# A vision-tower kernel: the opening of its attention phase reordered, sines and turns of its token stage in PSUM, layernorm steps of each attention sequence moved by one unit

**Profiler page.** The page is one execution under the profiler, slowest core; times in us unless marked ns, Lnnn a source line. Parts: engine busy times, 40 slices in busy tenths (PEclk is TensorE's granted clock), DMA queues, the critical chain, the costliest instruction groups (busy, mean ns, idle before and its releaser), DMA issues. The chain is left out here.

```text
span 1621.1 us, 28957 instructions
## 1 busy us (share of the span) xinstructions
PE 1414.4 (87%) x10021; PEld 1126.7 (70%) x10021; DVE 872.4 (54%) x2171; ACT 681.0 (42%) x1507; POOL 544.5 (34%) x524
## 2 busy tenths in 40 slices
PE   0888877999999999999999975868988989999998
...
PEclk9999858999999999999999996879999989999998
...
GB/s 217 1 1 1 141 386 356 1 0 0 0 0 0 0 0 0 0 0 0 0 0 0 1 1 55 209 60 42 46 26 40 39 93 105 105 106 105 112 213 146
DMA packets 71693, 105.77 MB, mean 65 GB/s; under 512 B 7824, under 2 KB 56144, under 8 KB 71360
## 3 DMA queue, kind: packets, MB, share of 16 engines
...
## 5 line engine op out<-in xcount | busy, mean ns | idle before, releaser
L940 ACT ACTIVATE prob<-scores,neg_max 128x257 f32<-128x257 f32 x256 | 119.1, 471 | 201.4 <-DVE neg_max L1024 200.9
L794 PE MATMUL bank<-qkv_input_hi,qk_weights_hi 128*128 128x256 f32 x512 | 160.9, 314 | 4.4 <-issue 2.9
L448 PE MATMUL s4d_acc<-mix,prod_re 128*128 128x128 f32 (+1 forms) x512 | 101.6, 281 | 62.9 <-DVE mix L412 41.9
L794 PE MATMUL bank<-qkv_input_hi,qk_weights_lo 128*128 128x256 f32 x512 | 145.8, 285 | 0.0
L794 PE MATMUL bank<-qkv_input_lo,qk_weights_hi 128*128 128x256 f32 x512 | 145.5, 284 | 0.0
L485 POOL TENSOR_TENSOR ln_pair<-ln_square 128x512 f32<-128x512 f32 (+2 forms) x34 | 41.9, 1232 | 298.8 <-ACT ln_square L507 298.6
L548 POOL TENSOR_TENSOR ln_out<-ln_centred,ln_inv 128x1024 f32<-128x1024 f32 (+1 forms) x17 | 38.2, 2247 | 305.0 <-PE bank L813 274.8
L448 PEld LDWEIGHTS s4d_acc<-mix,prod_re 128*128 128x128 f32 x512 | 78.7, 194 | 66.7 <-issue 41.9
L794 PEld LDWEIGHTS bank<-qkv_input_hi,qk_weights_hi 128*128 128x128 f32 x512 | 98.5, 192 | 35.1 <-issue 34.3
L1024 DVE TENSOR_REDUCE neg_max<-scores 128x2 f32<-128x514 f32 x128 | 88.2, 689 | 45.9 <-PE scores L712 44.9
L450 PE MATMUL s4d_acc<-mix,prod_im 128*128 128x128 f32 (+1 forms) x512 | 100.0, 277 | 0.0
...
...
## 6 DMA issues: line engine op xcount, KB each, us to landing
expert_rows_by_region<-zeros SPq DMA_DIRECT2D x34, 1024.0 KB, 10.7
...
gate<-in_gate POOLq DMA_DIRECT2D x4, 704.0 KB, 10.6
...
```

Of the source, the lines that this page charges most:

```text
L448: nc.tensor.matmul(out, prod_re[:, half, k].rearrange("p a b -> p (a b)"), moving, start=True, stop=False)
L794: ins = nc.tensor.matmul(proj[:, query, :], ws[:, which, k, cols], xs[:, k, :], start=(k == 0 and n == 0), stop=(k == KC - 1 and n == 2))
L940: nc.scalar.activation(prob[:, u % 2, hh, :], scores[:, u % 2, hh, 0:KEYS], ACT.Exp, bias=neg_max[:, u, hh:hh + 1], accum_out=denom[:, u, ...
```

**Timings so far.**

| | us |
|---|---|
| median of 3 runs (1625.66 to 1632.62) | 1628.49 |
| the profiled execution | 1622.99 |
| its span, first to last instruction | 1621.1 |
| PE busy in it | 1414.4 (87%) |
| DVE, ACT, POOL busy | 872.4, 681.0, 544.5 |

**Task.**

```
K = exp(w*dt*arange(512)) summed with coefficients   # token stage: 16 sequences x 256 tokens x 512 features
h = concat([cls_tok, 2*K.real], axis=1)              # 16 x 257 x 512
h = h + attention(layernorm(h))                      # 8 heads of 64, Wq Wk Wv Wo with biases
h = h + experts(layernorm(h))                        # shared expert and top 2 of 8 routed experts
```

**Patch.** In the token stage `sine` and `uround` move to PSUM; three squares of the norm and the second part of `blk` move from DVE to POOL. The class projections become rows: the class vector is held, one column wide, and the weights move 512 columns wide, four matmuls for each; ACT copies the row, and one-row matmuls turn it into columns. The layernorm of the tokens comes first on POOL, the class token's runs on DVE, PE and ACT in tiles of 1 to 4 columns; the weight splits stand between its steps. The row of V, its columns and the product with Wo stand between the projections of sequence 0. In each sequence mean and centring go from unit 4 to 5, variance and inverse root from 6 to 7, PE's two waits for `feats_stored` ahead of them go, and `weigh(b, 6)` comes ahead of `turn(b, 7)`. In the experts phase four semaphores are merged into others.

```diff
@@ -137,8 +135,14 @@
                   for s in range(2)]
+        wave_bank = ctx.enter_context(nc.psum_tensor("sines_and_turns", [P, 3, 512], F32))
+        waves_of = [wave_bank[:, s, 0:GROUP * POWERS].rearrange("p (h k) -> p h k", k=POWERS) for s in range(3)]
+        sine, uround = waves_of[0:2], waves_of[2]
...
@@ -220,6 +224,17 @@
                 log_magnitudes(1)
+                pool.wait_ge(act_par, 2)
+                nc.gpsimd.tensor_tensor(tmp[:, 2], neg_wre[:], neg_wre[:], ALU.mult).then_inc(pool_chain, 1)
+                nc.gpsimd.tensor_tensor(tmp[:, 5], w_im[:], w_im[:], ALU.mult).then_inc(pool_chain, 1)
+                pool.wait_ge(pool_chain, 2)
+                nc.gpsimd.tensor_tensor(tmp[:, 2], tmp[:, 2], tmp[:, 5], ALU.add).then_inc(pool_chain, 1)
+                pool.wait_ge(blk_spread, 4)
+                pool.wait_ge(gain_done, 4)
+                nc.gpsimd.tensor_tensor(blk[:, 1], blk_re[:], gains[1], ALU.mult).then_inc(pool_chain, 1)
+                nc.gpsimd.tensor_tensor(blk_sine[:], blk_im[:], gains[0], ALU.mult).then_inc(pool_chain, 1)
+                pool.wait_ge(pool_chain, 5)
+                nc.gpsimd.tensor_tensor(blk[:, 1], blk[:, 1], blk_sine[:], ALU.subtract).then_inc(blk_done, 1)
...
@@ -248,7 +263,7 @@
                         act.wait_ge(power_done, g - 1)
-                    nc.scalar.activation(sine[:, g % 2], u[:, g % 2], ACT.Sin, scale=-TURN,
+                    nc.scalar.activation(sine[g % 2], u[:, g % 2], ACT.Sin, scale=-TURN,
...
@@ -334,7 +349,7 @@
                     dve.wait_ge(mag_done, g + 1)
-                    nc.vector.tensor_tensor(power[:, s], sine[:, s], damp[:, s], ALU.mult).then_inc(power_done, 1)
+                    nc.vector.tensor_tensor(power[:, s], sine[s], damp[:, s], ALU.mult).then_inc(power_done, 1)
...
@@ -371,9 +386,7 @@
-                nc.vector.tensor_tensor(tmp[:, 2], neg_wre[:], neg_wre[:], ALU.mult)
-                link(nc.vector.tensor_tensor(tmp[:, 3], w_im[:], w_im[:], ALU.mult))
-                link(nc.vector.tensor_tensor(tmp[:, 2], tmp[:, 2], tmp[:, 3], ALU.add))
+                dve.wait_ge(pool_chain, 3)
...
@@ -386,13 +399,9 @@
                 nc.vector.tensor_tensor(blk[:, 0], blk[:, 0], blk_u, ALU.add).then_inc(blk_done, 1)
-                nc.vector.tensor_tensor(blk[:, 1], blk_re[:], gains[1], ALU.mult)
-                link(nc.vector.tensor_tensor(blk_sine[:], blk_im[:], gains[0], ALU.mult))
-                nc.vector.tensor_tensor(blk[:, 1], blk[:, 1], blk_sine[:], ALU.subtract).then_inc(blk_done, 1)
...
@@ -616,7 +634,13 @@
+        cls_sums = turned[:, 0, 0, 0:2]
+        cls_cols = turned[:, 1, 1, 0:4 * KC]
+        cls_rows_bank = [scores[0:1, 0, 0], scores[0:1, 0, 1], scores[0:1, 1, 0], scores[0:1, 1, 0]]
+        row_homes = [t.rearrange("p a b -> p (a b)")[0:1, half * FEATURES:(half + 1) * FEATURES]
+                     for t in (queries[:], v[:]) for half in range(2)]
+        cls_out_bank = scores[:, 1, 1]
...
@@ -674,24 +700,18 @@
             def _(pool):
+                ln.pool_sum(pool, tokens(0), 0)
...
-                pool.wait_ge(w_in, 80)
...
-                ln.pool_sum(pool, tokens(0), 1)
-                ln.pool_sum_squares(pool, 1)
-                pool.wait_ge(cls_made, 1)
-                ln.pool_scale(pool, 1)
+                ln.pool_sum_squares(pool, 0)
+                ln.pool_scale(pool, 0)
...
@@ -836,71 +856,89 @@
-                def project_cls(which, col, x):
...
+                def cls_row(n, which, x):
...
+                    if n == 3:
+                        pe.wait_ge(row_stored, 3)
+                    for k in range(KC):
+                        ins = nc.tensor.matmul(cls_rows_bank[n], x[:, k:k + 1], w[which][:, k, :],
+                                               start=(k == 0), stop=(k == KC - 1))
+                    ins.then_inc(cls_proj, 1)
...
+                def cls_columns(n):
...
+                    pe.wait_ge(row_stored, n + 1)
                     for oc in range(KC):
-                        at = CLS_PROJ + col + oc
-                        for k in range(KC):
-                            ins = nc.tensor.matmul(even[:, at:at + 1], w[which][:, k, oc * P:(oc + 1) * P], x[:, k:k + 1],
...
+                        ins = nc.tensor.matmul(cls_cols[:, n * KC + oc:n * KC + oc + 1],
+                                               row_homes[n][:, oc * P:(oc + 1) * P], c["ident"][0:1, 0:1],
+                                               start=True, stop=True, skip_group_check=True)
...
                 pe.wait_ge(w_in, 80)
-                project_cls(WO, 8, bias[:, WV, :])
+                pe.wait_ge(cls_chain, 1)
+                nc.tensor.matmul(cls_sums[:, 0:1], c["mean_w"][:], cls_stat[:, 0:1], start=True,
+                                 stop=True).then_inc(cls_chain, 1)
+                ln.pe_mean(pe, 0)
+                pe.wait_ge(cls_chain, 5)
+                nc.tensor.matmul(cls_sums[:, 1:2], c["mean_w"][:], cls_stat[:, 1:2], start=True,
+                                 stop=True).then_inc(cls_chain, 1)
+                cls_row(0, WO, bias[:, WV, :])
+                ln.pe_variance(pe, 0)
                 pe.wait_ge(cls_made, 1)
-                ln.pe_mean(pe, 1)
...
-                project_cls(WV, 12, cls_x).then_inc(cls_proj, 1)
-                pe.wait_ge(cls_made, 6)
-                for k in range(KC):
...
+                cls_row(1, WQ, cls_x)
+                cls_row(2, WK, cls_x)
+                for n in range(3):
+                    ins = cls_columns(n)
...
                 pe.wait_ge(w_lo_done, 2)
-                pe.wait_ge(cls_made, 13)
...
                     project(0, i)
+                    if i == 1:
+                        cls_row(3, WV, cls_x)
...
+                        ln.pe_mean(pe, 1)
+                        pe.wait_ge(cls_made, 5)
+                        cls_columns(3).then_inc(cls_proj, 1)
+                    if i == 5:
+                        pe.wait_ge(cls_made, 6)
+                        for k in range(KC):
+                            ins = nc.tensor.matmul(cls_out_bank, cls_v_cols[:, k].rearrange("p a h -> p (a h)"),
+                                                   w[WO][:, k, :], start=(k == 0), stop=(k == KC - 1))
+                        ins.then_inc(cls_proj, 1)
+                pe.wait_ge(cls_made, 4)
...
+                pe.wait_ge(cls_made, 13)
...
                         score(b, u)
-                        if u == 4 and normed:
-                            pe.wait_ge(feats_stored, PAIRS * b + 2)
-                            ln.pe_mean(pe, b + 3)
-                        if u == 6 and normed:
-                            pe.wait_ge(feats_stored, PAIRS * b + 3)
-                            ln.pe_variance(pe, b + 3)
+                        if u == 5 and normed:
+                            ln.pe_mean(pe, b + 2)
+                        if u == 7 and normed:
+                            ln.pe_variance(pe, b + 2)
...
                         turn(b, u - 1)
-                        if u == 4 and normed:
...
-                        if u == 6 and normed:
...
+                        if u == 5 and normed:
+                            pe.wait_ge(ln.centred_done, b + 3)
+                        if u == 7 and normed:
+                            pe.wait_ge(ln.var_taken, b + 3)
...
                         project(b + 1, UNITS - 1)
+                    weigh(b, UNITS - 2)
                     turn(b, UNITS - 1)
-                    weigh(b, UNITS - 2)
...
@@ -971,26 +1009,39 @@
+                def store_row(n, turn):
+                    act.wait_ge(cls_proj, turn)
+                    nc.scalar.copy(row_homes[n], cls_rows_bank[n]).then_inc(row_stored, 1)
...
+                act.wait_ge(w_in, 80)
+                nc.scalar.copy(w_hi[:, WQ], w[WQ]).then_inc(w_hi_done, 1)
+                ln.act_square(act, 0)
+                nc.scalar.copy(w_hi[:, WK], w[WK]).then_inc(w_hi_done, 1)
+                store_row(0, 1)
+                act.wait_ge(cls_chain, 7)
+                nc.scalar.activation(cls_stat[:, 1:2], cls_stat[:, 2:3], ACT.Ln).then_inc(cls_chain, 1)
+                ln.act_log(act, 0)
+                act.wait_ge(cls_chain, 8)
+                nc.scalar.activation(cls_stat[:, 3:4], cls_stat[:, 1:2], ACT.Exp, scale=-0.5).then_inc(cls_chain, 1)
+                ln.act_exp(act, 0)
                 store_x_hi(0)
+                store_row(1, 2)
+                store_row(2, 3)
                 act.wait_ge(w_lo_done, 2)
-                act.wait_ge(cls_proj, 1)
                 nc.scalar.copy(v_hi[:], w[WV]).then_inc(vo_hi_done, 1)
-                act.wait_ge(cls_made, 13)
+                act.wait_ge(cls_made, 4)
...
                     store_projected(0, i)
+                    if i == 1:
+                        store_row(3, 5)
...
+                        ln.act_square(act, 1)
+                act.wait_ge(cls_made, 13)
...
@@ -1000,10 +1051,10 @@
                         store_turned(b, u - 1)
```

(42 more changed lines are left out.)

130 lines of the change are left out of this document (57 added, 73 removed).

**After the run.** Run time went down by 3.4%.

The changed kernel takes 1572.36 us (median of four executions, 1569.82 to 1576.42), the kernel before in the same session 1627.08 (1624.65 to 1632.62): a ratio of 0.9661, 95% interval 0.9628 to 0.9694, or 54.7 us less. The forecast was 49.5 less. The profiled execution took 1569.82 us with a span of 1567.9, against 1622.99 and 1621.1 before: 53.2 off the span.

What follows compares the result with a forecast made beforehand. DVE bound the token stage, PE the sequences, one-column low-clock PE matmuls the attention opening. -13 - 16.5 - 20 = -49.5 took the profiled 1622.99 to 1573.5; that execution being 5.5 below the median, forecast 1579, range 1564 to 1601.

Steps and rivals of the forecast that it cites:

- Token stage: Whole stage: 14 groups each 1.0 us shorter, at 8.1, less 1 for a later opening; -13 us, bounds +2 and -21.
- L412 has two SBUF operands and still collides: Token-stage group: the L412 add stays held beside POOL, a 1.24 us term of the 8.1 us loop.
- angle step taken at 0.47: Token-stage group: with `uround` in PSUM one angle step, free of POOL, takes 0.47 us start to start in the loop.
- The opening: Token stage's start: squares and block factor steps moved to POOL end at 39.3 instead of 37.6, 1.7 us later.
- Rival 1: Token stage: PSUM operands don't free DVE, so the stage is +2, the sum -34.5 and the time 1594; chance 0.12.
- Attention opening: From the token stage's end: projections start 22.5 us earlier, 1.7 gained warm, 7.7 given back between them; -16.5 us net.
- warm start: Attention opening: projections start at full clock instead of half, which gives 1.7 us more.
- Rival 2: Attention opening: the clock stays low in the rows, -9 for the opening, -42 in sum, time 1586.5; chance 0.13.
- Sequences: Attention sequences: PE idle time of 1.72 us goes, a 0.3 wait stays; 1.4 gained in each of 14, -20 us.
- signs of being wrong: A group above 9 us, PE idle at 2.0 in a sequence, or another stretch, experts above all, changed by over 2.
- Rival 3: Sequences: the root's table loads on ACT take the gain back; -29.5 in sum, time 1599; chance 0.13.
- rival 4: Sequences: the variance comes late and PE waits in unit 7, by 7.1 us if the chain doubled; +50, 1678; chance 0.02.

Runs made afterwards that it cites:

- experiment 5: Changed kernel with the sequences' mean and variance back in units 4 and 6 behind their feats_stored waits, swap of last weigh and turn kept; 1602.5 us, ratio 0.9858.
- experiment 8: Changed kernel with sequences wholly as before: mean and variance in units 4 and 6 with waits, last turn ahead of last weigh; 1600.2 us, ratio 0.9823.
- experiment 9: Changed kernel in its new order, each class projection as 16 one-column products instead of rows, product with Wo behind the variance; 1583.3 us, ratio 0.9739.
- experiment 2: Changed kernel with only `sine` in PSUM and `uround` back in SBUF; 1582.4 us, ratio 0.9716.
- experiment 1: Changed kernel with both `sine` and `uround` back in SBUF; 1586.7 us, ratio 0.9746.
- experiment 3: Changed kernel with only `uround` in PSUM and `sine` back in SBUF; 1582.6 us, ratio 0.9729.
- experiment 4: Changed kernel with the three block factor steps moved from GpSimd back to VectorE, the squares still on GpSimd; 1570.9 us, ratio 0.9657.
- experiment 6: Changed kernel with only the sequence's last turn ahead of the last weigh again; 1575.5 us, ratio 0.9694.
- experiment 7: Changed kernel with the two feats_stored waits kept, in the new units 5 and 7; one execution, 1569.6 us.

**Why the sum of the prediction held, and which of its steps missed.**

**Token stage (-13, measured -12.2).** The reading that two SBUF operands collide with GpSimd and one in PSUM doesn't was right, and so were the free steps and a loop of 8.1 us a group (7.94), set by hand-overs between the engines and not by DVE's sum: PE waits 0.58 us in each group for DVE's second product and DVE 0.23 for PE. "L412 has two SBUF operands and still collides" did not hold in the changed kernel's profile: that term of the loop was 0.6 and not 1.24. The angle step taken at 0.47 is in this loop L337, which I had left out as a step that can be held, and it took 1.04 start to start. The two misses cancel, and that is luck. In the other pattern, that of experiments 5, 8 and 9, both terms are as forecast (L421 at 1.4 to 1.6, L337 at 0.55), and a group takes 8.18; the changed kernel's profile has the 2.4 us better one. "`sine` in PSUM: nothing taken" was wrong: experiment 2 makes it 5.9 us of the loop alone.

The Trainium skill says ("SBUF — State Buffer", section "Who interferes with whom") that a VectorE instruction with two SBUF inputs contends with a GpSimd one that reads SBUF, that one with at most one SBUF input outside the two-port modes doesn't, and that the order of issue decides who waits. The trace agrees for every step that was moved, the move of the stall included, and for the order by the two starts above, 0.09 ahead and 0.27 behind.

The opening was forecast at +1.7 and came to +2.7: POOL was done at 40.4, outside the bound of 39.8. The collision was priced about right, 10.0 us for the six steps where 10.2 was taken. The term that missed is their start, 30.41 and not 29.1. L342 and L345 in PSUM each take about 0.61 and 0.54 us where nothing collides, against 0.42 and 0.56 in SBUF, so the PSUM write costs the first 0.19. Beside the squares on GpSimd three steps of VectorE at 11 to 14 us took 0.70, 0.85 and 1.36 in place of 0.28, 0.56 and 0.96. The two together used up the 1.2 us that I let the squares bring: VectorE came to its reciprocal at 24.32, before at 24.26. Rival 1, that PSUM operands don't free DVE, is refuted by experiment 1.

**Attention opening (-16.5, measured -19.5).** Projections start 26.4 us nearer to the token stage's end (22.5 forecast). The step that failed is the clock ahead of the rows Q and K: I had costed the row of Wo and the variance at 1.2 GHz, and they ran partly at 2.4 (0.87 granted over the whole stretch), so Wo's row ended at 182.05, out of the variance's way, which POOL's sum at 182.17 then released, and the class vector was ready 13.9 us after the token stage in place of 16.1. That is 2.2 of the 3.9; rows Q and K were 0.9 faster, and the 0.8 for a row's store was hidden, since the columns began as the rows ended. Given back between the projections: 7.0 net of the warm start (6.0 forecast).

Rival 2, that the clock stays low in the rows, is refuted for the rows: it rose within them. Behind them it is open. All profiles but experiment 9's have the same code here. In seven of these twelve the clock in the first 4 us of projections was 1.00, and 46.2 to 46.5 us pass from the token stage's end to the first class scores; in the five others (experiments 1 to 4 and 8) it was 0.50 to 0.65, and 48.0 to 50.7 us pass. The warm start that I forecast came in the changed kernel's profile, and no run tells what decides it.

**Sequences (-20, measured -21.6).** 13 of the distances between sequences went from 44.76 to 43.08, -1.68 each where -1.4 was forecast. The waits for features and for the last turn are gone, and one of 0.24 us stands ahead of the class scores, forecast at 0.3. PE's idle time in a sequence fell by 1.54, from 2.02 to 0.48, and its busy time by 0.13, for which I had nothing. Experiments 5 to 8 assign it: with the new place the removed waits and the swap are worth nothing, so the place of the mean and variance does all of it; in the old place the swap costs 6.4. What I read from the swap's own rows was only what unit 6 costs. In the last sequence, where no normalisation is left to move, the swap makes `weigh` wait; PE timeline of the changed kernel:

```profile
905.44 0.91 PE L757 MATMUL weighed<-prob_t,values 128*64 128x128 f32 x6 [2.21 <-DVE feats_lo L1096]
```

The kernel before has no such wait there; it waits 1.33 us ahead of the last turn, as experiment 6 does, which takes the swap back. From the last class scores to the first output product (L854) pass 41.2 us before, 41.0 in experiment 6 and 42.0 in the changed kernel: the swap costs about 1 us here. The whole stretch behind the last class scores is 2.3 us longer than before; for the rest there is a lower clock (0.73 in the 19 us up to 919, 0.90 in the 16.5 up to 972.5 before). I had nothing for this. It is one of the signs of being wrong that the prediction names: another stretch changed by over 2 us. Rival 3, the table loads that take the gain back, and rival 4, the late variance, did not occur: in the sequence shown no idle time stands ahead of either statistic.
